# Large loads behind x and the key pack; the query bias' scores added ahead, the query scaled by a turned root; the first cross exp and its turns in halves

### What does this kernel compute?

```python
x = x + self_attn(layernorm(x))              # 8 heads of 16, causal, with a geometric term
# cross-attention, one head of 128
q = layernorm(x) @ Wq + bq                   # Wq 128 x 128
k = ctx @ Wk + bk                            # ctx 1601 x 64
v = ctx @ Wv + bv
x = x + softmax(q @ k.T) @ v
# experts: up 128 -> 512, gelu, down 512 -> 128
x = x + normed(shared(layernorm(x)) + sum_of_top2(layernorm(x)))
```

### What was edited?

Three things are changed. The loads of the context, its rows and the experts are issued when `x_in` and `key_in` have landed, and the cross pack by ACT behind its first copies. The bias' part of the scores is a matmul of its own into PSUM (`bq2` is formed turned), to which the query's part is added; the query is formed turned, copied by ScalarE, and multiplied by `rstd` that is spread and turned on TensorE. The first exp of 512 rows becomes two of 256, each with its own turns, and the sums are reordered and other PSUM banks used.

```diff
--- before.py
+++ after.py
@@ -49,7 +49,7 @@
 MASKED = -1.0e30
 UNSCALED = 3
 
-FILL_START, FILL_LOAD, FILL_OWN, FILL_OTHER, FILL_RAW, FILL_ROW, FILL_QX, FILL_EXP, FILL_COPY = 10, 12, 4, 3, 6, 6, 6, 8, 2
+FILL_START, FILL_LOAD, FILL_OWN, FILL_OTHER, FILL_RAW, FILL_ROW, FILL_EXP, FILL_COPY = 10, 12, 4, 3, 2, 5, 8, 2
 
 X_PACK = [("x_own", C), ("x_other", C)]
 KEY_PACK = [("wkT", C), ("dirs", C), ("hs", 1), ("seen", 1), ("head_mask", 2), ("wq", C)]
@@ -145,10 +145,10 @@
         w2, bq2 = sb("w2", [P, P + 1]), sb("bq2", [P, P + 1])
         x1cT = sb("x1cT", [P, P])
 
-        qrow, qx = sb("qrow", [P, P + 1]), sb("qx", [P, P])
+        raw, qx, q_bias = sb("raw", [P, P + 1]), sb("qx", [P, P]), sb("q_bias", [P, 1])
         nmax2, low, shift = sb("nmax2", [P, 3]), sb("low", [P, 2]), sb("shift", [P, 2])
         cprobs, cprobsT = sb("cprobs", [P, NK]), sb("cprobsT", [P, KT, P])
-        cden, total = sb("cden", [P, 3]), sb("total", [P, 2])
+        cden, total = sb("cden", [P, 4]), sb("total", [P, 3])
 
         rescale, crden = sb("rescale", [P, 1]), sb("crden", [P, 2])
         crdenT, mixed = sb("crdenT", [P, 2 * P]), sb("mixed", [P, 2, P])
...
@@ -216,9 +217,9 @@
 
 
         raw_bank, row_bank = bank(6)[:, 0:P + 1], bank(5)[:, 0:P]
-        cturn_bank = [bank(0), bank(2), bank(4), bank(5)]
-        TURNS = [(0, 4), (4, 8), (8, 11), (11, KT)]
-        early_bank, late_bank = bank(1)[:, 0:P], bank(3)[:, 0:P]
+        cturn_bank = [bank(0), bank(1), bank(2), bank(4), bank(5)]
+        TURNS = [(0, 2), (2, 4), (4, 8), (8, 11), (11, KT)]
+        early_bank, late_bank = bank(3)[:, 0:P], bank(1)[:, 0:P]
         crden_bank = bank(0)[:, 0:2 * P]
         x2cT_bank = bank(6)[:, 0:P]
         late_width = STEPS[2][0][1] - STEPS[2][0][0]
@@ -239,6 +240,9 @@
         def _(sp):
             sp.dma_start(x_in[:], x_pack).then_inc(x_loaded, 16)
             sp.dma_start(wv_in[:], w_v).then_inc(wv_loaded, 16)
+
+            sp.wait_ge(x_loaded, 16)
+            sp.wait_ge(key_loaded, 16)
             sp.dma_start(cT[:], ctxT).then_inc(cT_loaded, 16)
             sp.dma_start(crows[:].rearrange("p j d -> p (j d)"), ctx_rows).then_inc(crows_loaded, 16)
             sp.dma_start(ffn_in[:], ffn_pack).then_inc(ffn_loaded, 16)
@@ -398,7 +402,9 @@
             keys = cross_in[:, c_at["wkT2"].start:c_at["bk"].stop]
             mm(w2_bank, cf("wqT"), keys, start=True, stop=True)
             turn_head(3)
-            mm(bq2_bank, cf("bq").to_broadcast([P, P]), keys, start=True, stop=True).then_inc(weights_filled, 1)
+            query_bias = cf("bq").to_broadcast([P, P])
+            mm(bq2_bank[:, 0:P], cf("wkT2"), query_bias, start=True, stop=True)
+            mm(bq2_bank[:, P:P + 1], query_bias, cf("bk"), start=True, stop=True).then_inc(weights_filled, 1)
             turn_head(4)
             mm(wv_bank, cf("wvT2"), centre[:], start=True, stop=True)
             turn_head(5)
@@ -417,35 +423,39 @@
             sum_heads(range(GROUPS, H)).then_inc(sum_filled, 1)
             mm(x1_bank, ident[:], x0[:], start=True, stop=False)
 
+            def step(s, factor, first):
+                for half, (lo, hi, at, b) in enumerate(STEPS[s]):
+                    rows = slice(half * KD, (half + 1) * KD)
+                    to = BANK - (hi - lo) if half == 0 else 0
+                    last = mm(bank(b)[:, to:to + hi - lo], factor[rows, 0:P], cT[rows, at:at + hi - lo],
+                              start=first, stop=not first)
+                return last
+
+
+            pe.wait_ge(cT_loaded, 16)
+            pe.wait_ge(w2_ready, 1)
+            step(1, bq2, True)
             pe.wait_ge(wout_ready, 1)
             pe.wait_ge(oT_ready, 1)
             mm(x1_bank, oT[:], wout[:], start=False, stop=True).then_inc(x1_filled, 1)
             mm(x1cT_bank, wout[:, 1:V], oT[:], start=False, stop=True).then_inc(x1cT_filled, 1)
 
 
-            fill(FILL_RAW, 0)
-            pe.wait_ge(w2_ready, 1)
+            step(0, bq2, True)
             pe.wait_ge(x1cT_ready, 1)
-            mm(raw_bank, x1cT[:], w2[:], start=True, stop=True).then_inc(raw_filled, 1)
-            fill(FILL_ROW, 0)
-            pe.wait_ge(row_ready, 1)
-            tr(row_bank, qrow[:, 0:P], ident[:]).then_inc(row_turned, 1)
-            fill(FILL_QX, 0)
-
-            def step(s):
-                for half, (lo, hi, at, b) in enumerate(STEPS[s]):
-                    rows = slice(half * KD, (half + 1) * KD)
-                    to = BANK - (hi - lo) if half == 0 else 0
-                    last = mm(bank(b)[:, to:to + hi - lo], qx[rows], cT[rows, at:at + hi - lo],
-                              start=True, stop=True)
-                last.then_inc(cscore_filled, 1)
-
-            pe.wait_ge(cT_loaded, 16)
+            mm(raw_bank[:, 0:P], w2[:, 0:P], x1cT[:], start=True, stop=True)
+            mm(raw_bank[:, P:P + 1], x1cT[:], w2[:, P:P + 1], start=True, stop=True).then_inc(raw_filled, 1)
+            fill(FILL_RAW, 2, 256, start=False)
+            pe.wait_ge(rstd_ready, 3)
+            tr(row_bank, rstd[:, 2:3].to_broadcast([P, P]), ident[:]).then_inc(roots_turned, 1)
+            fill(FILL_ROW, 2, 256, start=False)
+
             pe.wait_ge(qx_ready, 1)
-            step(0)
-            step(1)
+            step(0, qx, False).then_inc(cscore_filled, 1)
+            step(1, qx, False).then_inc(cscore_filled, 1)
             pe.wait_ge(wv_ready, 1)
-            step(2)
+            step(2, bq2, True)
+            step(2, qx, False).then_inc(cscore_filled, 1)
 
 
             value_bias = cf("bv").to_broadcast([P, P])
@@ -480,21 +490,25 @@
             fill(FILL_EXP, 6, 256, start=False)
             pe.wait_ge(cprobs_ready, 1)
             turn_run(0)
-            fill(FILL_COPY, 6, 256, start=False)
+            fill(1, 6, 256, start=False)
             pe.wait_ge(cprobs_ready, 2)
             turn_run(1)
             fill(FILL_COPY, 6, 256, start=False)
+
             pe.wait_ge(cprobs_ready, 3)
+            sum_run(0, early_bank, (0, 1), ())
             turn_run(2)
+            sum_run(1, early_bank, (), ())
+            pe.wait_ge(cprobs_ready, 4)
             turn_run(3)
-            sum_run(0, early_bank, (0, 1), ())
-            sum_run(1, early_bank, (), (6, 7)).then_inc(mixed_filled, 1)
+            turn_run(4)
+            sum_run(2, early_bank, (), (6, 7)).then_inc(mixed_filled, 1)
             pe.wait_ge(crden_ready, 1)
             for n in range(2):
                 last = tr(crden_bank[:, n * P:(n + 1) * P], crden[:, n:n + 1].to_broadcast([P, P]), ident[:])
             last.then_inc(crden_turned, 1)
-            sum_run(2, late_bank, (8, 9), ())
-            sum_run(3, late_bank, (), (KT - 2, KT - 1)).then_inc(mixed_filled, 1)
+            sum_run(3, late_bank, (8, 9), ())
+            sum_run(4, late_bank, (), (KT - 2, KT - 1)).then_inc(mixed_filled, 1)
             values(0, False)
             values(1, True)
             values_x2(0, False)
@@ -557,12 +571,12 @@
                              ).then_inc(var_ready, 1)
 
             act.dma_start(key_in[:], key_pack).then_inc(key_loaded, 16)
-            act.dma_start(cross_in[:], cross_pack).then_inc(cross_loaded, 16)
             act.wait_ge(causal_ready, 1)
             copy(masks[:, 0:P], causal[:, 0:P]).then_inc(seen_ready, 1)
             act.wait_ge(key_loaded, 16)
             copy(geo[:], kf("dirs"), scale=kf("hs")).then_inc(geo_ready, 1)
             copy(masks[:, P:T], kf("seen").to_broadcast([P, P])).then_inc(seen_ready, 1)
+            act.dma_start(cross_in[:], cross_pack).then_inc(cross_loaded, 16)
             act.wait_ge(wkg_filled, 1)
             copy(wkg[:], bank(4)[:, 0:C], scale=1.0 / math.sqrt(D)).then_inc(wkg_ready, 1)
             act.wait_ge(centred, 1)
@@ -592,32 +606,35 @@
             act.wait_ge(rden_turned, 1)
             copy(rdenT[:], rden_bank).then_inc(rdenT_ready, 1)
             act.wait_ge(weights_filled, 1)
+            copy(bq2[:], bq2_bank)
             copy(wout[:], wout_bank).then_inc(wout_ready, 1)
-            copy(w2[:], w2_bank, scale=math.sqrt(C))
-            copy(bq2[:], bq2_bank).then_inc(w2_ready, 1)
+            copy(w2[:], w2_bank, scale=math.sqrt(C)).then_inc(w2_ready, 1)
             sum_squares(2, x1_filled)
             act.wait_ge(x1cT_ready, 1)
             copy(wv2[:], wv_bank).then_inc(wv_ready, 1)
+            act.wait_ge(raw_filled, 1)
+            copy(raw[:], raw_bank).then_inc(raw_ready, 1)
 
             def exp_keys(n, dst, src, group):
                 a.activation(dst, src, ACT.Exp, bias=shift[:, group:group + 1],
                              accum_out=cden[:, n:n + 1]).then_inc(cprobs_ready, 1)
 
             act.wait_ge(early_ready, 1)
-            exp_keys(0, cprobs[:, 0:2 * T], even[:, T:3 * T], 0)
-            exp_keys(1, cprobs[:, 2 * T:4 * T], even[:, 5 * T:7 * T], 0)
+            exp_keys(0, cprobs[:, 0:T], even[:, T:2 * T], 0)
+            exp_keys(1, cprobs[:, T:2 * T], even[:, 2 * T:3 * T], 0)
```

(44 more changed lines are left out.)

### Where does the old version spend its time?

The page is one execution under the profiler, slowest core; times in us unless marked ns, Lnnn a source line. Parts: engine busy times, 40 slices in busy tenths (PEclk is TensorE's granted clock), DMA queues, the critical chain, the costliest instruction groups (busy, mean ns, idle before and its releaser), DMA issues.

```text
span 48.2 us, 1064 instructions; the slowest of 8 cores (47.4 to 48.2 us)
## 1 busy us (share of the span) xinstructions
PE 42.6 (88%) x387; PEld 36.8 (76%) x387; DVE 25.8 (54%) x84; ACT 25.7 (53%) x88; POOL 7.0 (15%) x25
## 2 busy tenths in 40 slices
PE   1997999999999887996999999999999999999300
PEld 1885979549955766785887789999999999999200
DVE  0008523499980243597880412892698994276520
ACT  0661347389968330009864941199999967620000
POOL 5651960000000040000000031019200000000000
PEclk9999999999999999999999999999999999999997
DMA  0499599999999999998960000000000000000001
GB/s 0 61 342 222 181 270 316 300 337 265 306 357 337 320 326 337 347 340 261 272 172 29 0 0 0 7 7 0 0 0 0 0 0 0 0 14 0 0 0 54
DMA packets 1733, 6.96 MB, mean 144 GB/s; under 512 B 320, under 2 KB 832, under 8 KB 1344
## 3 DMA queue, kind: packets, MB, share of 16 engines
q1 hardware_dynamic: 1440, 6.43, 44.9%
q10 hardware_dynamic: 288, 0.46, 2.7%
HBM read 6.83 MB, written 0.07 MB: 143 GB/s over the span
## 4 chain that ended last, share of the span: by engine, by line
PE 72%; DVE 8%; DMA 8%; issue 2%; ACT 2%; POOL 1%; DVEq 0%; POOLq 0%
PE even L512 17%; PE odd L525 17%; DMA key_in<-key_pack 8%; PE even L375 4%; PE even L467 4%; PE odd L387 3%; DVE nmax L716 3%; PE even L459 3%; PE odd L473 2%; ACT cprobs L603 2%; PE odd L331 2%; PE odd L459 1%; PE even L439 1%; PE even L357 1%; PE odd L316 1%
## 5 line engine op out<-in xcount | busy, mean ns | idle before, releaser
L525 PE MATMUL odd<-expert_in,hid 128*128 128x128 f32 x72 | 9.1, 276 | 0.0
L525 PEld LDWEIGHTS odd<-expert_in,hid 128*128 128x128 f32 x72 | 8.6, 192 | 0.0
L639 ACT ACTIVATE hid<-even,ffn_in 128x128 f32<-128x128 f32 x24 | 6.5, 377 | 1.1 <-PE even L512 1.1
L512 PE MATMUL even<-x3T,expert_in 128*128 128x128 f32 x48 | 6.4, 277 | 0.0
L512 PEld LDWEIGHTS even<-x3T,expert_in 128*128 128x128 f32 x48 | 5.8, 192 | 0.0
L316 PE MATMUL odd<-zeros 128*128 128x128 bf16 x41 | 4.8, 279 | 1.0 <-DVE zeros L654 1.0
L271 POOL TENSOR_TENSOR rstd<-var_eps,minus_half 128x1 f32<-128x1 f32 x4 | 2.2, 549 | 22.3 <-ACT squares L556 20.9
L316 PEld LDWEIGHTS odd<-zeros 128*128 128x128 bf16 x41 | 4.0, 131 | 1.2 <-DVE zeros L654 1.0
L639 ACT ACTIVATE hid<-pre,ffn_in 128x128 f32<-128x128 f32 x12 | 3.6, 387 | 1.1 <-DVE pre L759 1.1
L795 DVE SCALAR_TENSOR_TENSOR acc<-odd,mix,acc 128x128 f32<-128x128 f32 x8 | 2.8, 350 | 2.1 <-PE odd L525 2.0
L603 ACT ACTIVATE cprobs<-even,shift 128x512 f32<-128x512 f32 x2 | 1.4, 682 | 4.1 <-DVE shift L724 4.1
(11 more groups left out here) (185 smaller groups left out, 77.9 us busy)
## 6 DMA issues: line engine op xcount, KB each, us to landing
expert_in<-expert_w SPq DMA_DIRECT2D x3, 1536.0 KB, 16.0
down_b_in<-down_b SPq DMA_DIRECT2D x1, 576.0 KB, 21.4
crows<-ctx_rows SPq DMA_DIRECT2D x1, 416.0 KB, 6.7
cT<-ctxT SPq DMA_DIRECT2D x1, 400.5 KB, 5.7
cross_in<-cross_pack ACTq DMA_DIRECT2D x1, 257.5 KB, 3.9
key_in<-key_pack ACTq DMA_DIRECT2D x1, 194.0 KB, 3.9
x_in<-x_pack SPq DMA_DIRECT2D x1, 128.0 KB, 3.0
wv_in<-w_v SPq DMA_DIRECT2D x1, 64.0 KB, 3.6
```

The lines of the kernel that those rows point to most:

```text
L512: last = mm(up_bank[e % 4][:, i * P:(i + 1) * P], up_in(e, i), x3cT[:] if e < UNSCALED else x3T[:], start=True, stop=True)
L525: last = mm(b, hid[:, e % 4, i, :], down_in(e, i), start=(i == 0), stop=(e < E and i == IT - 1))
L639: a.activation(hid[:, e % 4, i, :], pre[:, e, i, :] if e < UNSCALED else up_bank[e % 4][:, i * P:(i + 1) * P], ACT.Gelu, bias=ff("up_b")[: ...
```

### How fast was the old version?

| what | measured |
|---|---|
| time, median of 3 runs | 49.88 us (49.59 to 50.05) |
| the profiled execution: its own time | 49.98 us |
| its span in the trace, slowest core | 48.2 us (the eight cores: 47.4 to 48.2) |
| granted TensorE clock, mean of a core | 0.990 to 1.000 of full speed |
| busy share of PE, DVE, ACT, POOL | 88%, 54%, 53%, 15% |
| chain that ended last: PE, DVE, DMA, ACT | 72%, 8%, 8%, 2% |
| exp of a head in the self-attention, 128x256, on ScalarE | 468 ns |
| first exp of the cross-attention, 128x512, on ScalarE | starts 21.58, next one 22.26 us |
| from issue to landing: x_in, key_in, cross_in, cT, crows | 3.0, 3.9, 3.9, 5.7, 6.7 us |
| cross pack first read by TensorE (L396) | at 11.37 us |
| x1's product (L422) starts | 16.16 us |
| first product of the experts (L512) | at 28.10 us |

### What did the forecast say?

The prediction took the kernel to be one long chain through TensorE, beginning with the key pack's load. Its terms, -0.75 - 0.1 + 0.1 = -0.75, turned 49.88 into 49.1 us, with a range of 48.5 to 49.8 us.

### What happened to the run time?

Run time went up by 1.0%.

| | before | after |
|---|---|---|
| time, median of 14 runs each | 49.79 us (49.55 to 50.05) | 50.21 us (50.06 to 50.58) |
| ratio to before, 95% interval | | 1.0103 (1.0081 to 1.0124) |
| the profiled execution: its own time / slowest span | 49.98 / 48.2 us | 50.13 / 48.3 us |
| busy share of PE, DVE, ACT, POOL | 88, 54, 53, 15% | 91, 53, 55, 15% |
| chain that ended last: PE, DVE, DMA, ACT | 72, 8, 8, 2% | 83, 6, 0, 4% |

What follows compares the result with a forecast made beforehand.

Steps and rivals of the forecast that it cites:

- the loads at the front: At the kernel's start: key pack lands 0.5 to 1.0 us earlier, 0.75 likely, all of it reaching the turn L339.
- a shorter path: Cross query: the chain loses qrow, 0.36 us and its handover, about 0.4, as the root turns during the raw query's copy.
- one-column products: Query part, on TensorE: the added products of one column cost +0.1 us.
- The bias step ahead of x1: Cross query: one bias step before x1's product, startable at 15.82, pushes that product from 16.16 to about 16.35 us, +0.2.
- The query by a turned root: Cross query: root turned while the raw query is copied; the query part, bias step and added products included, gains about 0.1 us.
- The exp in halves: First cross exp: turns begin 0.3 us earlier, late exp about 0.26 later, TensorE's turns and sums stay as long; counted +0.1.
- The other side: Cross pack lands after 10.6, say 12: front gain lost, 0.6 added, 50.5 us; chance of slower by over 1%: 0.07.

### Why was the prediction wrong?

The kernel was forecast to become 0.7 us faster, 49.1 us, and became 0.42 us slower, 50.21. The main cause: two stretches of the chain grew by 0.85 us together, 0.44 by a bias step put ahead of the product that gives x1, and 0.41 by the first cross exp in halves with its turns and sums in a new order. They had been counted as 0.2 and 0.1. With both undone and the rest of the change kept, the kernel took 49.28 us, 0.9913 of before; with the exp whole again alone it took 49.79 us, with the step moved behind the root's turn alone 49.75 us. The forecast was added up as -0.75 for the loads at the front, -0.1 for the query (-0.4 for a shorter path, +0.2 for the bias step, +0.1 for one-column products) and +0.1 for the exp. The median core showed -0.37, +0.33 (-0.25, +0.44, +0.14) and +0.41, and -0.09 in the experts: all three terms were off the same way, by 0.3 to 0.4 us each.

**The loads at the front** were forecast to give 0.75 us, and gave 0.3 to 0.4: the first scores of the self-attention start 0.37 us earlier in the median core, and 0.44 earlier between the slowest cores (8.69 and 8.25). The mechanism held: the load of the key pack, 3.85 us at the start of the chain before, fell out of it. The size failed, for three reasons. The pack's own gain was read from the slowest core, where it took 3.85 us; over the eight cores it took 3.2 to 3.9 us before and 3.0 to 3.3 after, 0.37 less in the median, where 0.5 to 1.0 was forecast. A load that lands earlier meets the next limit: TensorE first ends its twelve fills, in the chain from 3.09 to 4.37 us with no wait behind them, so the first product starts at 4.17 on every core even where the pack was there by 3.8. And the normalised x, taken to be ready 1.2 us ahead of its turn, was so on the slowest core alone (1.05 us in the timeline): on the others it was ready 0.06 to 0.4 us ahead, on three of them TensorE had stood idle for it already, and after the change the turn starts 0.05 to 0.06 us behind it on four of the eight. With the loads' order alone the kernel took 49.54 us, 0.9939 of before.

The Trainium skill, page "DMA: Bandwidth & Descriptors", section "Queues, rings and completion order", states that each DMA engine takes turns between the queues that have work for it, packet by packet. The trace agrees as far as it shows both queues served at the same time: after the change the cross pack, on ScalarE's queue, and the context, on SyncE's, landed within 0.2 us of each other on five of eight cores (9.45 and 9.62 us on the slowest). Turn by packet is not to be seen in it. From issue to landing the cross pack took 4.1 to 6.0 us, against 3.9 to 6.6 before.

**The bias step ahead of x1** was forecast to push that product by 0.2 us, and pushed it by 0.44. Two sizes were off. Its length was taken as half of the 1.13 us that two steps span, 0.57; alone it holds TensorE for 0.63 us until the next product starts. And its start was taken from the end of the weights' copies on ScalarE, 0.10 us behind the start of `oT` before (15.82 and 15.72). But TensorE itself was busy until later, with the product of x's own part (15.22 + 0.42 = 15.64 after the change, from start to start): the step's product begins at 15.67, 0.25 us behind the start of `oT`. 0.25 + 0.63 is the 0.88 us measured, where 0.10 + 0.57 would have been 0.67, and 0.44 was the stretch before. `oT` was ready at 15.71, 0.59 us before the step let x1's product in. The step behind the root's turn, where five fills had been, cost nothing: 0.44 us from `oT` to x1 again, and 5.14 us from x1 to the exp.

**The query by a turned root** was forecast to shorten the chain by 0.4 and to pay 0.1 for one-column products. The saving is there where it was expected: from the raw query's product to the first scores it is 1.30 us instead of 1.75, so -0.45, and what ends last is now the raw query's copy by ScalarE (18.22 + 0.29), not the root. But from x1's product to the first exp only 5.42 - 5.17 = 0.25 is left of it. The other bias step, put ahead of the raw query's product, starts that product 0.11 us later behind x1's (1.27 instead of 1.16), and from the first scores to the exp it is 0.08 more (2.59 instead of 2.51); the forecast had neither. The one-column product of the bias and its neighbours cost 0.14 among the heads' turns.

**The exp in halves** was forecast to cost 0.1 us and cost 0.41. Two steps failed. The late exp's later start was foreseen, as 0.26 us (measured 1.57 to 1.58 us behind the first exp, against 1.34), but set against turns that begin 0.3 us earlier (measured 0.2). That earliness is worth nothing: with four turns done, TensorE waits for the third exp, and with the halves kept and the sums behind all turns the stretch was 4.19 us, 0.25 longer than with a whole exp (3.94). And TensorE's turns and sums were said to stay as long. With the sums between the turns they do not: 4.35 us, 0.16 more. The sixteen sums take 1.32 us in three runs and 1.02 in one, of which the turns give back 0.14.

The Trainium skill, page "ScalarE: Activation LUTs", section "Rules for kernel authors", budgets about 0.3 us for each activation and 0.83 ns for each element; by that, one more activation on the same columns is 0.3 us, an estimate. The trace has somewhat less: 0.47 + 0.45 us from start to start for two of 256 columns, against 0.68 for one of 512, so 0.24.

**The other side** was named as the cross pack landing late. It did not happen in the profiled execution of the change (2.51 us from scores to the first product with it on all cores) and is not the cause. It is real elsewhere: of the six profiled executions of kernels with the cross pack behind, three had one core of eight that came to it 0.4 to 0.7 us late, 0.4 with the loads' order alone, 0.6 with the bias step moved and 0.7 with the halves kept and the sums behind the turns, and in the first two that core was the slowest. How often that happens in runs without a profile stays open.

**Behind the reciprocals** all kernels with the new query part win 0.09 us. In them ScalarE begins the first gelu of the experts 0.09 us after its input, and in the kernels with the old query part 0.40 us after it; there TensorE's first products down and up then take 1.87 us instead of 1.79. Why ScalarE starts later there stays open.

### What carries over to other kernels?

Work moved ahead "into a wait" of an engine that goes in order costs what is left of its length when the operand that the chain waits for is ready: here 0.44 of 0.63 us. Look for a slot by the time the next chained input is ready, counting the engine's own queue ahead of it, and prefer one where fills stand. Halving an instruction helps only if whoever waits for the first half also has work until the rest is there, and it delays everything queued behind on the same engine, here by 0.24 us for one exp more. Before a load is made earlier, see what stands between its landing and its first reader in the reader's own queue, and take the load's time from all cores, not from the slowest.

### What did the hardware show beyond that?

Four bf16 products of 128 columns with the masks, at about 5 us, took 0.63 us on three cores of the kernel after and 0.39 to 0.51 on the others, though the granted clock reads 1.00 on all of them between 3 and 7 us. The lines are of core 6 and of core 3:

```profile
5.13 0.63 PE L340 MATMUL even<-masks,identb 128*128 128x128 bf16 x4
...
6.44 0.29 DVE L684 COPY xnT<-odd 128x128 f32<-128x128 f32 x1 [0.84 <-PE odd L343]
```

```profile
4.86 0.39 PE L340 MATMUL even<-masks,identb 128*128 128x128 bf16 x4
...
5.06 0.35 DVE L681 TENSOR_SCALAR xn<-x_in,mean_var,rstd 128x128 f32<-128x128 f32 x1
...
5.46 0.33 PE L343 MATMUL odd<-ident,xn 128*128 128x128 f32 x1
...
5.83 0.29 DVE L684 COPY xnT<-odd 128x128 f32<-128x128 f32 x1 [0.42 <-PE odd L343]
```

Both cores had run the same fills since 0.99 us; the twelve from 3.09 to 4.37 us are 0.107 us each, 128 columns at 1.2 GHz, the lower of the two levels. The three cores still at that pace at 5.1 us copied `xnT` at 6.44 us, the other five at 5.83 to 6.01, and the three are the slowest of the eight (48.3 us; the others 47.8 to 48.1). The kernel before has such cores too (0.63 us for the same four products on three cores, the slowest among them), so this does not account for the loss. Why the pace rises later on some cores stays open. The Trainium skill, page "TensorE: Matmul & The Clock Gate", section "Part 1: The HAM clock gate", gives 106.7 ns from start to start for 128 columns while the array is cold; the trace agrees with 0.107.
